# Decay exponents made one tile ahead, their exponentials written to the weighing buffer

**Profile.** How to read it: one execution, slowest core, us unless ns; L and a number is a source line. 1 busy time by engine, 2 the same in 40 slices (tenths; PEclk the granted TensorE clock), 3 DMA queues, 4 the chain that set the end, 5 groups by cost and what they waited for, 6 DMA issues and landing times. The chain is left out here.

```text
span 1737.5 us, 42992 instructions
## 1 busy us (share of the span) xinstructions
PE 1457.7 (84%) x11690; PEld 1133.5 (65%) x11691; DVE 1091.5 (63%) x4493; ACT 785.0 (45%) x2158; POOL 489.4 (28%) x520
## 2 busy tenths in 40 slices
PE   4759999999999999993667773079999999999797
PEld 3636777777777777663345452068888888888686
DVE  3336777777777877764788884246666666666122
ACT  3536666565666665651332310035445555555011
POOL 5200000000000000001457777534444444444100
PEclk9968999898998999885888887589999999999899
DMA  4213333333333333331133233255556556565685
GB/s 141 84 23 116 117 120 102 101 101 102 102 110 120 121 101 101 101 100 50 57 99 113 104 107 110 84 173 177 181 178 189 177 181 185 181 182 153 213 294 202
DMA packets 126310, 228.33 MB, mean 131 GB/s; under 512 B 38194, under 2 KB 83892, under 8 KB 126132
## 3 DMA queue, kind: packets, MB, share of 16 engines
q1 hardware_dynamic: 69488, 132.92, 24.1%
q0 software_dynamic: 20352, 57.37, 9.1%
q10 hardware_dynamic: 36420, 37.44, 7.9%
HBM read 102.21 MB, written 125.44 MB: 131 GB/s over the span
## 5 line engine op out<-in xcount | busy, mean ns | idle before, releaser
L1540 POOL DMA_INDIRECT y_rows<-p_y,p_to x228 | 218.8, 960 | 261.6 <-ACT p_y L1699 187.8
L1590 PE MATMUL p_y<-p_w,p_hT 88*128 x912 | 234.7, 379 | 0.0
L720 POOL TENSOR_TENSOR small<-small,c_minus_half 128x1 f32<-128x1 f32 x32 | 17.7, 552 | 715.7 <-DVE small L833 715.7
L1334 POOL DMA_INDIRECT x_rows<-row,scatter_to x192 | 189.1, 985 | 99.9 <-issue 56.6
L1673 ACT ACTIVATE p_th<-p_h 128x176 f32<-128x176 f32 x230 | 73.1, 318 | 299.7 <-DVE p_picked L1627 204.7
L1572 PE MATMUL p_h<-p_w,p_xT 128*128 x920 | 191.6, 331 | 11.4 <-DMA p_w<-in_w 4.3
L669 ACT ACTIVATE xbd<-xdt 32x128 f32<-32x128 f32 x512 | 157.1, 307 | 39.6 <-DVE xdt L780 34.1
L1590 PEld LDWEIGHTS p_y<-p_w,p_hT 88*128 88x128 f32 x912 | 154.9, 190 | 12.4
L1572 PEld LDWEIGHTS p_h<-p_w,p_xT 128*128 128x128 f32 x920 | 138.7, 191 | 37.0 <-issue 30.3
L1643 DVE SCALAR_TENSOR_TENSOR p_h<-p_th,p_h 128x176 f32<-128x176 f32 x230 | 77.8, 338 | 134.1 <-ACT p_th L1673 132.6
L734 DVE SCALAR_TENSOR_TENSOR acc<-xw,c_conv_w,acc 128x128 f32<-128x128 f32 x480 | 142.6, 347 | 26.7 <-ACT acc L638 22.2
(11 more groups left out here) (250 smaller groups left out, 2911.8 us busy)
## 6 DMA issues: line engine op xcount, KB each, us to landing
x_rows<-fill SPq DMA_DIRECT2D x128, 479.5 KB, 5.2
p_xe<-x_rows ACTq DMA_DIRECT2D x234, 137.0 KB
p_y<-y_rows SPq DMA_DIRECT2D x32, 768.0 KB, 5.4
p_w<-in_w SPq DMA_DIRECT2D x128, 176.0 KB
p_x<-in_x SPq DMA_DIRECT2D x16, 512.0 KB, 3.9
xin<-in_x SPq DMA_DIRECT2D x32, 128.0 KB, 2.1
out<-p_res ACTq DMA_DIRECT2D x8, 512.0 KB, 3.2
y_rows<-p_y,p_to POOLq DMA_INDIRECT x228
```

Of the source, the lines that this page charges most:

```text
L1334: nc.gpsimd.indirect_dma_start(tok["x_rows"], bass.IndirectOffsetOnAxis(ap=tok["scatter_to"][:, r, t, k:k + 1], axis=0), tok["row"][:, r, ...
L1540: pool.indirect_dma_start(y_rows, bass.IndirectOffsetOnAxis(ap=to[:, q], axis=0), ys[:, q], None)\
L1590: last = nc.tensor.matmul(ps_y[q % 2][:, 0:H], hT[:, q % 2, k * TILE:(k + 1) * TILE], w2[:, bass.ds(buffer, 1), k * H:(k + 1) * H].rearran ...
```

**Starting point.**

| what | value |
|---|---|
| time, median of runs | 1736.48 us |
| profiled execution, its own time | 1739.3 us |
| its span in the trace | 1737.5 us |
| TensorE busy, whole span | 1457.7 us (84%) |
| VectorE, ScalarE, GpSimd busy | 1091.5, 785.0, 489.4 us |
| 200 us of the scan (400 to 600): TensorE, VectorE, ScalarE busy | 192.72, 155.03, 123.71 us |
| granted TensorE clock in those 200 us | 0.91 |
| 200 to 600 us: TensorE's waits in front of the sums of squares | 13.9 us, 20 times |
| 200 to 600 us: VectorE's waits for the exponentials | 25.2 us, 20 times |
| decay sums, mean of one 512-column matmul instruction | 818 ns |
| exponential of one chunk, weighing of one chunk | 610 ns, 686 ns |

**Reference program.**

```python
dA = (dt * A).reshape(b, c, CH, NH).transpose(0, 3, 1, 2)
A_cum = jnp.cumsum(dA, axis=-1)
Lmat = jnp.exp(_segsum(dA))
Y_diag = jnp.einsum('bclhn,bcshn,bhcls,bcshp->bclhp', Ccn, Bcn, Lmat, Xc)
...
Y_off = jnp.einsum('bclhn,bchpn,bhcl->bclhp', Ccn, prev_states, state_decay)
Y = (Y_diag + Y_off).reshape(b, t, NH, P) + D[None, None, :, None] * Xh
y = y * jax.nn.silu(gate)
y = y * jax.lax.rsqrt(jnp.mean(y * y, -1, keepdims=True) + EPS) * norm_weight
out = jnp.einsum('bti,hi->bth', y, out_proj_w)
```

**Change tried.** The decay exponents of tile n+1 are made during round n, at the places where those of tile n were made before. ScalarE writes their exponentials into `m` instead of back into the bank; VectorE then multiplies `m` in place. A bank is free as soon as ScalarE has read it, and `m` of that half must have been used up by tile n-1. In ScalarE's order, the exponentials of chunks 0 and 1 move from ahead of the squares to behind them, at the start of the next round.

```diff
@@ TensorE
                 for ch in chunks:
                     if ch >= 2:
-                        pe.wait_ge(s[f"m{ch - 2}"], done(n))
+                        pe.wait_ge(s[f"e{ch - 2}"], done(n))
                     else:
-                        pe.wait_ge(s[f"state{ch}"], done(n, 1))
+                        pe.wait_ge(s[f"state{ch}"], done(n, 2))
...
-            def states(n, q, j):
-
+            def states(n, q, j, ahead):
+
+                if ahead > 0:
+                    pe.wait_ge(s[f"e{2 + j}"], done(n + 1))
...
                 if ahead > 0:
                     project_xbc(n + 1, 1)
-                decay_sums(n, q, (0, 1), use)
+                    decay_sums(n + 1, 1 - q, (0, 1), use + q)
                 if behind:
                     project_out(n - 1, 1 - q)
                 token_sums(n, q)
-                decay_sums(n, q, (2, 3), use)
+                if ahead > 0:
+                    decay_sums(n + 1, 1 - q, (2, 3), use + q)
                 within_chunks(n, q, (0, 1))
...
             project_xbc(0, 0)
+            decay_sums(0, 0, (0, 1), 0)
             project_xbc(0, 1)
+            decay_sums(0, 0, (2, 3), 0)
@@ ScalarE
-            def chunk_exps(n, chunks):
+            def chunk_exps(n, q, chunks):
+
+                act.wait_ge(s["y_diag"], done(n, 2))
                 for ch in chunks:
                     act.wait_ge(s[f"d{ch}"], done(n))
-                    nc.scalar.activation(ring[ch % 2][:], ring[ch % 2][:], ACT.Exp).then_inc(s[f"e{ch}"], 1)
+                    nc.scalar.activation(m[:, q, ch].rearrange("p a b -> p (a b)"), ring[ch % 2][:], ACT.Exp).then_inc(s[f"e{ch}"], 1)
...
             def tile_round(n, q, it, ahead=2):
+                if ahead > 0:
+                    chunk_exps(n + 1, 1 - q, (0, 1))
                 token_exps(n, q)
-                chunk_exps(n, (2, 3))
                 if ahead > 0:
+                    chunk_exps(n + 1, 1 - q, (2, 3))
                     conv_tanh(n + 1)
...
                 if ahead > 1:
                     newest_tap(n + 2, q)
-                if ahead > 0:
-                    chunk_exps(n + 1, (0, 1))
                 squares(n, q)
 
             newest_tap(0, 0)
+            chunk_exps(0, 0, range(CT))
...
             newest_tap(1, 1)
-            chunk_exps(0, (0, 1))
             tile_round(0, 0, 0)
@@ VectorE
-                    nc.vector.tensor_tensor(m[:, q, ch], ring[ch % 2][:].rearrange("p (a b) -> p a b", a=HG),
+                    nc.vector.tensor_tensor(m[:, q, ch], m[:, q, ch],
                                             cbm[:, q, ch][:, None, :].to_broadcast([128, HG, CH]), ALU.mult)\
```

More of the change, by code:

```diff
@@ L605, in tile_round @@
                     turn(n + 1, 1 - q)
-                states(n, q, 0)
+                states(n, q, 0, ahead)
                 if ahead > 0:
@@ L610, in tile_round @@
                     project_xbc(n + 2, 0)
-                states(n, q, 1)
+                states(n, q, 1, ahead)
             project_xbc(0, 0)
+            decay_sums(0, 0, (0, 1), 0)
             project_xbc(0, 1)
+            decay_sums(0, 0, (2, 3), 0)
             project_gate(0)
```

**Estimate beforehand.** The prediction took TensorE to bound the scan. Removing the stall, 21 us, gave 1715 us; about three quarters of 47 us from the clock brought it to 1680 us, range 1658 to 1717.

**Effect.** Run time went down by 3.9%.

The changed kernel took 1669.22 us (median; 1666.68 to 1670.33) beside 1736.94 us for the kernel before on the same chip: a ratio of 0.9613, 95% interval 0.9588 to 0.9639. The span of the changed kernel's trace is 1666.4 us instead of 1737.5. TensorE was busy 1398.7 us instead of 1457.7 with the same 11690 matmul instructions; VectorE (1089.8 us) and ScalarE (783.3 us) did the same work in about the same time as before (1091.5 and 785.0 us).

What follows compares the result with a forecast made beforehand.

Steps and rivals of the forecast that it cites:

- TensorE's wait for the square: Between output projection and sums of squares: 0.69 us idle each round would go, 21 us over 31 rounds, giving 1715 us.
- the 1.2 GHz stretch behind the stall: After the sums of squares: 1.5 us of lost work a round, 47 us in all, about three quarters expected back.
- the one-column matmuls: In the sums of squares: 1.05 us with little work stays, so the clock was expected to fall in some rounds, not most.
- VectorE's waits for the exponentials: In VectorE's weighing, each round: these waits would vanish, but they do not end last; no gain was counted.
- The prediction's way to a slower kernel: Cumulative sums wanted one round earlier: TensorE waiting 1.2 us for them each round in place of 0.69, about 1752 us.

**Why the prediction was right.**

**The main cause.** ScalarE's square, which TensorE needs for the sums of squares behind the output projection, now stands ahead of the two exponentials of the next tile instead of behind them. That place alone makes the gain: with the square moved in the old kernel, and nothing else of the change, the kernel took 1664.83 us (ratio 0.9576), the whole change 1669.22 us (ratio 0.9613). With the exponents made ahead and the square put back behind the exponentials, about 51 of the 68 us were lost again (1721.18 us).

**The stall.** The prediction named TensorE's wait for the square as the one that counts, and said that the square would come before TensorE asks for it. It does: the square ends 0.27 us before the sums of squares start. The size was read off too small, from the idle time in the trace, 0.69 us. The rounds (one for each tile of the scan) give 0.89 us: 18.89 us for a round with the stall at full clock, 18.00 us for one without. The idle time is counted from the modelled end of the output projection, and the start of the next matmul says more: 2.68 us after the projection's start with the stall, 1.83 us without.

**The clock.** The prediction took the 1.2 GHz stretch behind the stall for a second cost, 1.5 us a round, and expected three quarters of it back. This share was the one sized low: all of it came back, and the granted clock is 1.00 through 400 us of the scan. The old kernel's mean round is 20.48 us, and its rounds without a fall to 1.2 GHz take 18.89, so the falls cost 1.59 us a round, 46 us over 29 rounds, against 26 us for the stall. The larger part of the gain is the clock. That the price of 1.5 us came so near the mean is luck: it was read from one round, of 20.51 us, and taken for all, while the rounds run from 18.88 us without a fall to 21.94. The step was right for a reason that was only half known: I had put the fall down to rest, with the one-column matmuls as what might keep it alive in some rounds. With the stall kept and the sums of squares made 128 columns wide, no round fell, and the kernel took 1693.56 us, though its matmuls took 0.11 us more a round; with the one-column matmuls kept and the stall removed, no round fell either. Together they went with a fall in 15 of 21 rounds of the old kernel's trace.

The Trainium skill's page "TensorE: Matmul & The Clock Gate" (Part 1: The HAM clock gate) says that the clock gate has two ratios, half and full, and follows how busy TensorE has lately been. The traces agree: 0.50 for 1.8 us behind the stall in the old kernel, 1.00 through 400 us of the scan of the new one, and the falls went when the stall was removed or the matmuls behind it were given more columns.

**The exponents a tile ahead.** The prediction gave them no gain, since VectorE's waits for the exponentials do not end last. That held. Those waits went from 44.5 us over the kernel to almost none (1.4 us of idle time in front of the weighing), and the rounds are 18.00 us with or without them: with the square moved alone VectorE still waits 22.7 us in all, in rounds of 18.0 us. What was left out is their price at the start: TensorE waits 4.55 us for the load of the first cumulative sums and 2.81 us for the first exponentials, and the first output projection starts 8.5 us later. The sum of the prediction had no such term; the last two rounds, which gained 6.2 us together instead of twice 2.5, make up for a little of it. In all the forecast of 1680 us was 11 us too long: it had 21 us for the stall and 35 for the clock, where the 29 full rounds gave 26 and 46.

**The risk named.** The prediction's way to a slower kernel, cumulative sums that come too late in each round, did not show: in 400 us of the scan TensorE was busy 397.10 us, and there is no such wait behind the start.

**What stays open.** With the stall filled by matmuls that nobody reads and the one-column sums kept, 6 of 22 rounds of the trace still fell (median 1701.75 us, the traced execution 1708.67), though TensorE rested only 0.10 us there; in the changed kernel, with the same sums and no filling, none of 24 fell. With the exponents ahead and a stall of 0.59 us put back, 8 of 22 rounds of the trace fell (median 1721.18 us, the traced execution 1708.57). In these two traces the granted clock went to 0.50 later in the round than in the old kernel, 5.6 to 5.9 us after the output projection's start instead of 4.3 to 4.6. Each count is that of one execution, and the executions of these two kernels lie 14 and 40 us apart, so the counts can't be ranked closely. The rows do not say what decides in these cases between a round with a fall and one without.

**What to carry to other kernels.**

Look at the order of an in-order engine right ahead of the operation that the busiest engine waits for: here two exponentials that nobody needed yet stood there, and one swapped line gave all that a rebuilt pipeline gave. Read the granted clock behind each stall, over several rounds and not one: here a short wait, with one-column matmuls behind it, cost 0.89 us a round itself and 1.59 us more by the clock. When work is moved a tile ahead, count what the first tile now waits for.

**What the runs showed of the hardware.**

TensorE's stall of 0.69 us in front of the sums of squares cost no clock at all when the matmuls behind it had 128 columns (0 falls to 1.2 GHz in 23 rounds) and much when they had one (15 in 21). And added work that nobody reads made the kernel faster: 128 columns of ones instead of one cost 0.11 us each time and gained 43 us (1737.04 to 1693.56 us), and 0.76 us of such matmuls in the stall gained 37 us (1738.39 to 1701.75 us).
